# Centring a patch embedding through its weight: column sums taken on arrival, the token means made by a product of their own and added back at the end

## The chip, the cores and the metric

The kernel runs on one core of one Trainium2 chip. TensorE (PE) multiplies matrices into PSUM, VectorE (DVE), ScalarE (ACT) and GpSimd (POOL) do the elementwise work, and DMAs are issued from the queues of SyncE (SP) and ACT. Each engine works its own list in order, and semaphores join them. The metric is the device time in microseconds (us), lower is better.

## The reference

`x` is 16 images of 3x96x96, cut into 36 patches each: 576 tokens. D is 256.

```
h = patches(x) @ W.T + b                       # 768 -> 256
h = h + attn(layernorm(h))                     # one RWKV block: token shift, WKV scan, channel mix
h = h + ffn(layernorm(h))                      # 4-bit weights, 16-bit activations, gated, 768 wide

layernorm(x) = (x - mean(x)) / sqrt(var(x) + eps)        # over the 256 features
attn: h1 = layer_norm(x, ln1); k, v, r = mixes of h1 and its shift @ Wk, Wv, Wr
      x = x + (sigmoid(r) * wkv(k, v)) @ Wo.T; then the channel mix with Wkey, Wval, Wrec
```

## The kernel before

Features lie on the 128 partitions (two blocks, `FB`), tokens along the row, in two chunks `c` of 288 columns. Every engine's order is written out by hand. Each f32 product of 128x288 is two passes on PE in the trace, so its rows count twice the matmuls.

**Front.** SP issues the six pieces of chunk 0's patches, ACT the six pieces of the embedding weight `wtok` and then the small vectors `vecs`. PE runs nine products that only keep it busy (`warm`), then `embed_first`: 6 pieces by 2 output blocks. ACT and DVE evacuate one block each (`embed`, bias added). PE then takes the mean over features, a product with a matrix of 1/256 (`mean1`); DVE subtracts it (`deviation`, tile `dev`), ACT squares, PE makes the variance (`half_var`), ACT makes the inverse root (`rstd`), and DVE multiplies (`normalise`). Chunk 1's embedding fills PE between. Chunk 1's mean and variance stand between the heads of chunk 0.

**Middle.** For each chunk: shift and mix on DVE, `key_head`, `value_head` and `receptance_head` on PE, `key_out` on ACT, a small POOL addition, and then DVE's scans (`maxima` is the first) and elementwise work up to `rwkv`, whose result goes through `wkv_out`. While DVE works on chunk 0's scans, PE runs 28 warming products (`warm_wkv`). ACT's list there is `sigmoid_out(0, 0)`, `centre_out()` (four operations on the output weight `wo`), `key_out(1)`.

The embedding `h` keeps its mean. Because `wo` is centred, its own token mean is made apart by `out_means` on PE at about 93 us, evacuated into `lnr` (`out_mean`), and added to the result by `add_mean` near the end.

```
            def out_means(c):
                if c == 0:
                    pe.wait_ge(wo_mean_ready, FB)
                for k in range(FB):
                    last = pe.matmul(bank(OMB[c]), wo_mean[:, k, :], tmp[:, c, k, :],
                                     start=(k == 0), stop=(k == FB - 1))
                last.then_inc(omean_done, 1)
```

**Tail.** After the second layernorm the largest absolute value is spread over partitions (`spread_maxima`), the tokens are rounded (`x_q`, `x_hi`, `x_lo`), and `expand` makes gate and up products in tiles of six f16 passes.

Of the kernel before, what the change touches and what calls it, by code (L numbers as in the profile page):

```python
# [14 lines left out]
P = 128  # L15
# [6 lines left out]
WARM = 9  # L22
WARM_WKV = (12, 8, 8)
# [31 lines left out]
def build(nc, patches_d, vecs_d, wtok_d, wk_d, wv_d, wr_d, wo_d, wrec_d, wkey_d, wval_d, wgate_d, wup_d,  # L55
# [8 lines left out]
    with ctx:  # L64
# [28 lines left out]
        mean_w = sb("mean_w", P, P)  # L93
        eps1 = sb("eps1", P, 1)
# [64 lines left out]
        x_lo = sb("x_lo", P, CH, FB, CT, dtype=fp16)  # L159
        mx = sb("mx", P, 5, FK)  # L160
# [18 lines left out]
        wo_sum_ready, wo_shift_ready = sem("wo_sum_ready"), sem("wo_shift_ready")  # L179
        wo_mean_ready, wo_ready = sem("wo_mean_ready"), sem("wo_ready")  # L180
# [75 lines left out]
        TOKB, MEAN1, VAR1 = (0, 2), (4, 6), (6, 7)  # L256
# [5 lines left out]
        MEAN, VAR = (MEAN1, None, MEAN3), (VAR1, VAR2, VAR3)  # L262
# [83 lines left out]
        def _(act):  # L346
            for j in range(PIECES):
                act.dma_start(wtok[:, j, :], wtok_d[:, j, :]).then_inc(dma["in_wtok%d" % j], 16)
            act.dma_start(vecs[:, :, :], vecs_d).then_inc(dma["in_vecs"], 16)
# [3 lines left out]
            act.wait_ge(const_ready, 3)  # L353

            def embed(c, b):
                act.wait_ge(tok_done, FB * c + b + 1)
                act.activation(h[:, c, b, :], bank(TOKB[c] + b), ACT.Identity,
                               bias=tok_b[:, b:b + 1]).then_inc(h_ready, 1)

            def square(n, c):  # L360
                if (n, c) in HALVED:
                    act.wait_ge(dev_half_ready, HALVED.index((n, c)) + 1)
                    act.activation(sq[:, c, 0, :], dev[:, c, 0, :], ACT.Square).then_inc(sq_half_ready, 1)
                    act.wait_ge(dev_ready, CH * n + c + 1)
                    act.activation(sq[:, c, 1, :], dev[:, c, 1, :], ACT.Square).then_inc(sq_ready, 1)
                else:
                    act.wait_ge(dev_ready, CH * n + c + 1)
                    act.activation(cols(sq, c), cols(dev, c), ACT.Square).then_inc(sq_ready, 1)
# [120 lines left out]
            centre_out()  # L489
            key_out(1)  # L490
# [118 lines left out]
        def _(dve):  # L609
# [57 lines left out]
            def embed(c, b):  # L667
                dve.wait_ge(dma["in_vecs"], 16)
                dve.wait_ge(tok_done, FB * c + b + 1)
                dve.tensor_scalar(h[:, c, b, :], bank(TOKB[c] + b), tok_b[:, b:b + 1], None,  # L670
                                  ALU.add).then_inc(h_dve_ready, 1)

            def deviation(n, c):
                dve.wait_ge(mean_done, (0, None, CH)[n] + c + 1)
                if (n, c) in HALVED:
                    dve.tensor_tensor(dev[:, c, 0, :], h[:, c, 0, :], bank(MEAN[n][c]), ALU.subtract)\
                        .then_inc(dev_half_ready, 1)
                    dve.tensor_tensor(dev[:, c, 1, :], h[:, c, 1, :], bank(MEAN[n][c]), ALU.subtract)\
                        .then_inc(dev_ready, 1)
                else:  # L680
                    dve.tensor_tensor(cols(dev, c), cols(h, c), twice(bank(MEAN[n][c])), ALU.subtract)\
                        .then_inc(dev_ready, 1)
# [10 lines left out]
            def normalise(n, c):  # L693
                dve.wait_ge(rstd_ready, CH * n + c + 1)
                dst = (tmp, xv, dev)[n]
                dve.tensor_tensor(cols(dst, c), cols(dev, c), twice(lnr[:, c, 1 if n == 0 else 0, :]), ALU.mult)\
                    .then_inc(norm_ready, 1)

            def outer_norm(c):
                dve.wait_ge(rstd_ready, c + 1)  # L700
                dve.tensor_tensor(cols(x0, c), cols(dev, c), twice(lnr[:, c, 0, :]), ALU.mult)\
                    .then_inc(x0_ready, 1)
# [121 lines left out]

            dve.wait_ge(const_ready, 8)
            dve.wait_ge(dma["in_vecs"], 16)
# [11 lines left out]
            embed(0, 1)  # L838
            deviation(0, 0)
# [7 lines left out]
            deviation(0, 1)  # L847
# [54 lines left out]
            deviation(2, 0)  # L902
# [11 lines left out]
            deviation(2, 1)  # L914
# [43 lines left out]
            for c in range(CH):  # L958
                dve.wait_ge((xq_ready, xq_act_ready)[c], 1)
                dve.tensor_copy(cols(x_hi, c), cols(x_q, c)).then_inc(xhi_ready, 1)  # L960
                dve.wait_ge(xhi_ready, c + 1)
                dve.tensor_tensor(cols(x_lo, c), cols(x_q, c), cols(x_hi, c), ALU.subtract).then_inc(xlo_ready, 1)
# [111 lines left out]
        def _(pe):  # L1074
# [4 lines left out]

            def embed_first():  # L1080
# [30 lines left out]
            def key_head(c):  # L1111
# [4 lines left out]
                else:  # L1116
                    pe.wait_ge(ln_ready, 2 * CH)
# [12 lines left out]
            def receptance_head(c, m):  # L1130
                if c == 0:
                    pe.wait_ge(dma["in_wr"], 16)
                    pe.wait_ge(dev_ready, 1)
# [36 lines left out]
            def warm_wkv():  # L1170
                warm(WARM_WKV[0], 6)
                pe.wait_ge(weight_ready, 1)
                warm(WARM_WKV[1], 6)
                pe.wait_ge(den_ready, 1)
                warm(WARM_WKV[2], 6)

            def warm_mix():
                pe.wait_ge(dev_ready, CH + 1)
# [11 lines left out]

            def mean1(c):
                pe.wait_ge(h_ready, FB * c + 1)
                if c == 0:
                    half_mean(bank(MEAN1[0]), h, 0, 0)
                    pe.wait_ge(h_dve_ready, 1)
                    half_mean(bank(MEAN1[0]), h, 0, 1).then_inc(mean_done, 1)
                else:
                    pe.wait_ge(ln_ready, 2)
                    spread(bank(MEAN1[c]), h, c).then_inc(mean_done, 1)
# [70 lines left out]
            warm(9, 7)  # L1270
            embed_first()
            mean1(0)
# [4 lines left out]
            mean1(1)  # L1277
# [4 lines left out]
            receptance_head(0, 1)  # L1282
            warm_wkv()
# [151 lines left out]
```

## Time and profile before

| | us |
|---|---|
| median of three runs | 150.28 (149.94 to 150.38) |
| span of the profiled execution | 148.3 |
| PE busy | 128.8 (87%) |
| DVE busy | 120.2 (81%) |
| ACT busy | 84.3 (57%) |
| POOL busy | 22.9 (15%) |

The span runs from the first to the last instruction. No separate device time of the profiled execution is on record; the median lies 1.98 us above the span, which is what lies around it. The chain that ended last is PE 54%, DVE 26%, POOL 7%, ACT 6% and issue 4% of the span. A row of a timeline gives the start, the duration, engine, line, operation, output and inputs, count, and in brackets the idle time before it and who ended it.

### The profile page before, as it was taken

To read this page: it belongs to the slowest core of one execution; us is meant where nothing else is said; L and a number is where in the kernel's file an instruction comes from. 1 tells how busy PE (TensorE), PEld (TensorE's weight loads), DVE (VectorE), ACT (ScalarE), POOL (GpSimd) and SP (SyncE) were. 2 spreads that over 40 slices of the span, in tenths; PEclk is the share of its full clock that TensorE was granted. 3 is DMA by queue.
4 is the path that set the end of the run, shared out by engine and by line. 5 is a ranking of instruction groups with operands and counts; after the bars stand their busy time and mean duration, and the time that the engine had idled before them with its cause. 6 is when DMAs were issued, how large, how long until landed. Compare 5 with 4: busy or idle time off the path is not lost.

```text
span 148.3 us, 1983 instructions
## 1 busy us (share of the span) xinstructions
PE 128.8 (87%) x691; PEld 101.8 (69%) x691; DVE 120.2 (81%) x227; ACT 84.3 (57%) x161; POOL 22.9 (15%) x36
## 2 busy tenths in 40 slices
PE   6999989997699999999999998999998146676992
PEld 6867757895377677777777776678786036565781
DVE  0043598999999999689999969996589958999982
ACT  0312723875446869770578128966689597944400
POOL 3000000000000000000000000000069989750000
PEclk9999999999999999999999999999999855579999
DMA  4999993000000000000000000000000000000004
GB/s 142 335 379 420 426 411 139 0 0 0 0 2 0 7 0 0 0 0 0 0 0 4 0 0 0 0 4 2 0 0 0 0 0 4 0 0 0 0 0 159
DMA packets 4040, 9.03 MB, mean 61 GB/s; under 512 B 576, under 2 KB 2624, under 8 KB 3776
## 3 DMA queue, kind: packets, MB, share of 16 engines
q1 hardware_dynamic: 3024, 8.13, 14.4%
q10 hardware_dynamic: 1008, 0.80, 1.6%
q8 instruction: 5, 0.08, 0.2%
q14 instruction: 3, 0.02, 0.1%
HBM read 8.34 MB, written 0.59 MB: 60 GB/s over the span
## 4 chain that ended last, share of the span: by engine, by line
PE 54%; DVE 26%; POOL 7%; ACT 6%; issue 4%; DVEq 0%; POOLq 0%; ACTq 0%
PE ps L1077 16%; PE ps L1257 10%; PE ps L1339 4%; PE ps L1334 4%; PE ps L1335 4%; PE ps L1095 4%; PE ps L1086 4%; POOL arena L318 3%; PE ps L1168 3%; DVE mx L1019 3%; PE ps L1182 2%; POOL arena L326 2%; DVE arena L1023 2%; POOL arena L331 2%; DVE ffn_lo L659 2%
## 5 line engine op out<-in xcount | busy, mean ns | idle before, releaser
L1168 PE MATMUL ps<-mean_w 128*128 128x128 f32 x136 | 20.9, 319 | 3.8 <-POOL arena L342 1.4
L1168 PEld LDWEIGHTS ps<-mean_w 128*128 128x128 f32 x136 | 20.0, 232 | 5.0 <-POOL arena L342 1.8
L318 POOL TENSOR_SCALAR arena<-arena,fac 128x576 int16<-128x576 f32 x5 | 5.9, 1180 | 69.2 <-DVE fac L942 69.2
L1077 PE MATMUL ps<-xk,wkey 128*128 128x288 f32 x64 | 16.1, 407 | 0.0
L1257 PE MATMUL ps<-front,wval 128*128 128x288 f32 x64 | 16.0, 406 | 0.0
L1077 PEld LDWEIGHTS ps<-xk,wkey 128*128 128x128 f32 x64 | 12.1, 190 | 3.6 <-issue 0.4
L1257 PEld LDWEIGHTS ps<-front,wval 128*128 128x128 f32 x64 | 12.2, 190 | 3.4
L564 ACT ACTIVATE arena<-ps,wrow 128x288 f32<-128x288 f32 x24 | 11.6, 498 | 4.3 <-PE ps L1339 4.3
L1334 PE MATMUL ps<-x_hi,ffn_hi 128*128 128x288 f16 x48 | 12.7, 286 | 0.2 <-DVE x_hi L960 0.2
L1335 PE MATMUL ps<-x_hi,ffn_lo 128*128 128x288 f16 x48 | 12.7, 286 | 0.0
L463 ACT ACTIVATE front<-ps 128x288 f32<-128x288 f32 x16 | 6.6, 411 | 8.8 <-PE ps L1077 8.6
L1339 PE MATMUL ps<-x_lo,ffn_hi 128*128 128x288 f16 x48 | 9.8, 286 | 0.0
L1320 PE MATMUL ps<-ident,mx 128*128 128x128 f32 x5 | 1.9, 383 | 7.8 <-DVE mx L923 7.7
L827 DVE TENSOR_SCALAR floor<-vecs 128x2 f32<-128x2 f32 x1 | 0.2, 170 | 9.0 <-DMA vecs<-vecs_dram 9.0
L1334 PE MATMUL ps<-arena,ffn_hi 128*128 128x288 f16 x24 | 6.9, 286 | 0.5 <-DVE arena L1052 0.5
L1320 PEld LDWEIGHTS ps<-ident,mx 128*128 128x128 f32 x5 | 0.8, 153 | 9.3 <-DVE mx L923 9.3
L456 ACT ACTIVATE ffn_hi<-ps 128x512 f16<-128x512 f32 x9 | 4.8, 591 | 4.0 <-PE ps L1152 4.0
L1339 PE MATMUL ps<-arena,ffn_hi 128*128 128x288 f16 x24 | 6.9, 286 | 0.1
L1335 PE MATMUL ps<-arena,ffn_lo 128*128 128x288 f16 x24 | 6.9, 286 | 0.0
L1152 PE MATMUL ps<-ident,ffn_raw 128*128 128x128 f32 x36 | 6.2, 322 | 0.4 <-DVE ffn_lo L659 0.4
L968 DVE TENSOR_REDUCE mx<-arena 128x1 f32<-128x576 f32 x6 | 4.4, 751 | 2.6 <-ACT arena L564 2.5
L312 POOL TENSOR_TENSOR arena<-arena,floor 128x16 f32<-128x16 f32 x2 | 0.6, 290 | 36.9 <-ACT arena L395 36.9
(164 smaller groups left out, 314.4 us busy)
## 6 DMA issues: line engine op xcount, KB each, us to landing
wkey<-wkey_dram SPq DMA_DIRECT2D x1, 1024.0 KB, 10.4
wval<-wval_dram SPq DMA_DIRECT2D x1, 1024.0 KB, 12.4
front<-patches_dram SPq DMA_DIRECT2D x6, 144.0 KB, 4.1
front<-patches_dram SPq DMA_DIRECT2D x1, 864.0 KB, 6.3
front<-wtok_dram ACTq DMA_DIRECT2D x6, 128.0 KB, 4.2
ffn_raw<-wgate_dram SPq DMA_DIRECT2D x1, 768.0 KB, 8.4
ffn_raw<-wup_dram SPq DMA_DIRECT2D x1, 768.0 KB, 13.8
ffn_raw<-wdown_dram SPq DMA_DIRECT2D x1, 768.0 KB, 15.1
```

Source lines behind the costliest of these rows:

```text
L318: pool.tensor_scalar(dst[:, m, :], src[:, m, :], fac[:, i:i + 1], 0.0, ALU.mult, ALU.add)\
L463: act.activation(hidden[:, m, c * CT:(c + 1) * CT], bank(KEYB[m % 2]), ACT.Relu)\
L564: act.activation(dst[:, m, c * CT:(c + 1) * CT], bank(TILEB[(CH * m + c) % 6]), ACT.Copy, scale=wrow[:, i, m:m + 1]).then_inc(ready, 1)
L1077: last = pe.matmul(dst, w[:, k, m * P:(m + 1) * P], src[:, c, k, :], start=(k == 0), stop=(k == blocks - 1))
L1086: last = pe.matmul(bank(TOKB[0] + m), wtok[:, k, m * P:(m + 1) * P], patches[:, 0, k, :], start=(k == 0), stop=(k == PK - 1))
L1095: last = pe.matmul(bank(TOKB[c] + m), wtok[:, k, m * P:(m + 1) * P], patches[:, c, k, :], start=(k == 0), stop=(k == PK - 1))
L1152: last = pe.transpose(ps[:, WTB[g], j * P:(j + 1) * P], ffn_raw[:, i, (m * kb + k) * P:(m * kb + k + 1) * P], ident[:, :])
L1168: pe.matmul(ps[:, b, 0:P], mean_w[:, :], mean_w[:, :], start=True, stop=True)
L1257: last = pe.matmul(bank(VALB[c] + m), wval[:, k, m * P:(m + 1) * P], hidden[:, k, c * CT:(c + 1) * CT], start=(k == 0), stop=(k == HK - 1))
L1334: pe.matmul(dst, w[0][:, k, ws], hi(k, c), start=start and k == ks[0], stop=False)
L1335: pe.matmul(dst, w[1][:, k, ws], hi(k, c), start=False, stop=False)
L1339: last = pe.matmul(dst, w[0][:, k, ws], lo(k, c), start=False, stop=stop and k == ks[-1])
```

## The change

- SP's queue now carries the weight pieces, ACT's the patch pieces, with `vecs` behind the second patch piece.
- DVE takes each weight piece as it lands, sums each row over the 256 outputs, and rewrites the piece as 256 times itself minus that sum. PE waits for that, piece by piece, and for the mean of the bias (`bias_mean`, two products of one column), which stands before the fourth piece. The evacuations scale by 1/256 and add the centred bias, so `h` is centred as it is written.
- `mean1` and the first two `deviation`s are gone; squares and normalisations read `h`.
- The token means of the embedding are made from the weight's row sums: ACT fills `wtok_mean` with six copies of 128x128, PE runs `embed_mean`, 12 products, ACT evacuates them (`hmean_out`), and an identity product adds each to `out_means`.
- 28 warming products become 6, behind `embed_mean`; the nine at the start become seven. DVE's small preparations (`floor`, `wneg`, `wseg`) move behind the first evacuation.

```
+            def hmean_out(c):
+                act.wait_ge(hmean_done, c + 1)
+                act.activation(hmean[:, c, :], bank(HMEANB[c]), ACT.Identity, bias=tok_mean[:, 0:1])\
+                    .then_inc(hmean_ready, 1)
...
             sigmoid_out(0, 0)
             centre_out()
+            hmean_out(0)
+            hmean_out(1)
             key_out(1)
...
+            def centre_weights(j):
+                dve.wait_ge(dma["in_wtok%d" % j], 16)
+                dve.tensor_reduce(wtok_sum[:, j:j + 1], wtok[:, j, :], AX.X, ALU.add).then_inc(wtok_sum_ready, 1)
+                dve.wait_ge(wtok_sum_ready, j + 1)
+                dve.tensor_scalar(wtok[:, j, :], wtok[:, j, :], float(D), wtok_sum[:, j:j + 1], ALU.mult, ALU.subtract)\
+                    .then_inc(wtok_ready, 1)
...
+            def embed_mean(c):
+                if c == 0:
+                    pe.wait_ge(wtok_mean_ready, PK)
+                pe.wait_ge(ln_ready, 2 * (c + 1))
+                for k in range(PK):
+                    last = pe.matmul(bank(HMEANB[c]), wtok_mean[:, k, :], patches[:, c, k, :], start=(k == 0),
+                                     stop=(k == PK - 1))
+                last.then_inc(hmean_done, 1)
...
             def embed_first():
                 for k in range(PK):
-                    if k * PIECES % PK == 0:
-                        pe.wait_ge(dma["in_wtok%d" % (k * PIECES // PK)], 16)
-                        pe.wait_ge(dma["in_patch0_%d" % (k * PIECES // PK)], 16)
+                    if k == 3:
+                        bias_mean()
+                    pe.wait_ge(wtok_ready, k + 1)
+                    pe.wait_ge(dma["in_patch0_%d" % k], 16)
...
-                    pe.wait_ge(ln_ready, 2 * CH)
+                    pe.wait_ge(hmean_ready, CH)
                 pe.wait_ge(mix_ready, 3 * FB * c + FB)
                 project(wk, xk, KB, k_done, c)
...
             def warm_wkv():
-                warm(WARM_WKV[0], 6)
-                pe.wait_ge(weight_ready, 1)
-                warm(WARM_WKV[1], 6)
+                pe.wait_ge(kp_ready, 1)
                 pe.wait_ge(den_ready, 1)
-                warm(WARM_WKV[2], 6)
+                warm(WARM_WKV, 0)
...
                 for k in range(FB):
-                    last = pe.matmul(bank(OMB[c]), wo_mean[:, k, :], tmp[:, c, k, :],
-                                     start=(k == 0), stop=(k == FB - 1))
-                last.then_inc(omean_done, 1)
+                    pe.matmul(bank(OMB[c]), wo_mean[:, k, :], tmp[:, c, k, :], start=(k == 0), stop=False)
+                if c == 0:
+                    spread_maxima(0)
+                pe.matmul(bank(OMB[c]), ident[:, :], hmean[:, c, :], start=False, stop=True).then_inc(omean_done, 1)
```

PE, before, from the embedding of chunk 1 to the output product of chunk 0 (`front` holds patches and `wtok`; `wo` marks `wkv_out`):

```order
L1095 MATMUL ps<-front 128x288 x9
L1102 MATMUL ps<-h,mean_w 128x288 x2
L1077 MATMUL ps<-xk,wk 128x288 x4
L1077 MATMUL ps<-xv,wv 128x288 x4
L1102 MATMUL ps<-sq,mean_w 128x288 x2
L1077 MATMUL ps<-xr,wr 128x288 x4
L1168 MATMUL ps<-mean_w 128x128 x28
L1077 MATMUL ps<-xk,wk 128x288 x4
L1077 MATMUL ps<-tmp,wo 128x288 x4
```

PE, now, the same place (`front,ffn_lo` is `embed_mean`, whose weight lies in the room of `ffn_lo`):

```order
L1157 MATMUL ps<-front 128x288 x9
L1122 MATMUL ps<-xk,wk 128x288 x4
L1122 MATMUL ps<-xv,wv 128x288 x4
L1164 MATMUL ps<-sq,mean_w 128x288 x2
L1122 MATMUL ps<-xr,wr 128x288 x4
L1137 MATMUL ps<-front,ffn_lo 128x288 x12
L1230 MATMUL ps<-mean_w 128x128 x6
L1122 MATMUL ps<-xk,wk 128x288 x4
L1122 MATMUL ps<-tmp,wo 128x288 x4
```

The mean of chunk 1 is gone ahead of the key head, and twelve products of 288 columns and six warming ones stand where 28 warming ones stood.

ACT, before, from the sigmoid of chunk 0 to the key evacuation of chunk 1 (`arena<-ps 128x16x36`):

```order
L437 ACTIVATE arena<-arena 128x576
L405 ACTIVATE wo_mean<-mean_w,wo_sum 128x128
L407 ACTIVATE wo<-wo,wo_shift 128x256
L405 ACTIVATE wo_mean<-mean_w,wo_sum 128x128
L407 ACTIVATE wo<-wo,wo_shift 128x256
L395 ACTIVATE arena<-ps 128x16x36
```

ACT, now, the same place (`x_lo<-ps` is `hmean_out`, which writes into the room of `x_lo`):

```order
L465 ACTIVATE arena<-arena 128x576
L428 ACTIVATE wo_mean<-mean_w,wo_sum 128x128
L430 ACTIVATE wo<-wo,wo_shift 128x256
L428 ACTIVATE wo_mean<-mean_w,wo_sum 128x128
L430 ACTIVATE wo<-wo,wo_shift 128x256
L435 ACTIVATE x_lo<-ps,tok_mean 128x288 x2
L418 ACTIVATE arena<-ps 128x16x36
```

Two evacuations stand between the output weight and the key evacuation, and the key head of chunk 1 on PE waits for both.

PE, before, from the output means to the first gate product:

```order
L1214 MATMUL ps<-tmp,wo_mean 128x288 x2
L1320 MATMUL ps<-ident,mx 128x128
L1214 MATMUL ps<-tmp,wo_mean 128x288 x2
L1168 MATMUL ps<-mean_w 128x128 x3
L1334 MATMUL ps<-x_hi,ffn_hi 128x288
```

PE, now, the same place:

```order
L1264 MATMUL ps<-tmp,wo_mean 128x288 x2
L1371 MATMUL ps<-ident,mx 128x128
L1267 MATMUL ps<-x_lo,ident 128x288
L1264 MATMUL ps<-tmp,wo_mean 128x288 x2
L1267 MATMUL ps<-x_lo,ident 128x288
L1230 MATMUL ps<-mean_w 128x128 x3
L1385 MATMUL ps<-x_hi,ffn_hi 128x288
```

Both identity products stand behind the spreading of the maximum (`ident,mx`) and ahead of the first gate product.

## Rows read from the trace of the kernel before

**Rows 1.** The page: the span.

```profile
span 148.3 us, 1983 instructions
```

**Rows 2.** Timeline of the front, 1 to 17 us.

```profile
1.13 4.11 PE L1168 MATMUL ps<-mean_w 128*128 128x128 f32 x18 [1.13 <-POOL eps L299]
...
5.08 5.99 PE L1086 MATMUL ps<-front 128*128 128x288 f32 x24
...
10.68 0.50 ACT L357 ACTIVATE h<-ps,vecs 128x288 f32<-128x288 f32 x1 [1.58 <-PE ps L1086]
11.20 0.52 DVE L670 TENSOR_SCALAR h<-ps,vecs 128x288 f32<-128x288 f32 x1 [0.41 <-PE ps L1086]
...
11.23 1.29 PE L1182 MATMUL ps<-h,mean_w 128*128 128x288 f32 x4 [0.17 <-ACT h L357]
...
12.56 0.46 DVE L676 TENSOR_TENSOR dev<-h,ps 128x288 f32<-128x288 f32 x1 [0.84 <-PE ps L1182]
...
13.82 1.13 PE L1182 MATMUL ps<-sq,mean_w 128*128 128x288 f32 x4
...
14.99 0.50 ACT L373 ACTIVATE lnr<-ps,eps 128x288 f32<-128x288 f32 x1 [1.13 <-PE ps L1182]
...
16.63 0.76 DVE L696 TENSOR_TENSOR tmp<-dev,lnr 128x576 f32<-128x576 f32 x1 [3.25 <-ACT lnr L382]
```

**Rows 3.** DMA issues of ACT: first and last weight piece, vectors; us to landing.

```profile
front<-wtok_dram ACTq DMA_DIRECT2D x1, 128.0 KB, 2.9
...
front<-wtok_dram ACTq DMA_DIRECT2D x1, 128.0 KB, 5.1
vecs<-vecs_dram ACTq DMA_DIRECT2D x1, 12.0 KB, 5.3
```

**Rows 4.** Groups by form on DVE: busy us, mean ns of one.

```profile
L613 DVE TENSOR_REDUCE bmax<-ffn_raw 128x48 f32<-128x1536 f32 x3 | 5.2, 1748 | 0.0
...
L808 DVE TENSOR_REDUCE wo_sum<-wo 128x2 f32<-128x512 f32 x1 | 0.7, 681 | 0.0
L835 DVE TENSOR_SCALAR wseg<-wseg,wneg 128x288 f32<-128x288 f32 x2 | 0.7, 370 | 0.0
```

**Rows 5.** Timeline of the key head of chunk 0, 19 to 25 us.

```profile
19.75 0.95 DVE L712 SCALAR_TENSOR_TENSOR xk<-dm,vecs,hn 128x288 f32<-128x288 f32 x2
...
20.98 2.10 PE L1077 MATMUL ps<-xk,wk 128*128 128x288 f32 x8
...
23.12 0.65 ACT L395 ACTIVATE arena<-ps 128x576 f32<-128x576 f32 x1 [3.27 <-PE ps L1077]
...
24.26 1.39 DVE L718 TENSOR_TENSOR_SCAN arena<-wseg,arena 128x592 f32<-128x592 f32 x1 [0.39 <-POOL arena L312]
```

**Rows 6.** Timeline around the key head of chunk 1, 35 to 41 us.

```profile
35.42 0.76 DVE L776 SCALAR_TENSOR_TENSOR arena<-xr,arena 128x576 f32<-128x576 f32 x1
...
35.65 2.18 PE L1077 MATMUL ps<-xk,wk 128*128 128x288 f32 x8 [1.10 <-DVE xk L712]
...
36.21 0.69 ACT L437 ACTIVATE arena<-arena 128x576 f32<-128x576 f32 x1 [1.58 <-DVE arena L776]
...
38.18 0.63 ACT L395 ACTIVATE arena<-ps 128x576 f32<-128x576 f32 x1
...
39.93 1.39 DVE L718 TENSOR_TENSOR_SCAN arena<-wseg,arena 128x592 f32<-128x592 f32 x1
```

**Rows 7.** The chain that ended last: start, us, what.

```profile
48.56 12.08 PE ps L1077 x48
```

**Rows 8.** Timeline of PE, 94 to 97 us.

```profile
94.17 1.14 PE L1214 MATMUL ps<-tmp,wo_mean 128*128 128x288 f32 x4
95.15 0.83 PE L1168 MATMUL ps<-mean_w 128*128 128x128 f32 x6
96.19 0.28 PE L1334 MATMUL ps<-x_hi,ffn_hi 128*128 128x288 f16 x1 [0.21 <-DVE x_hi L960]
```

**Rows 9.** PE's idle stretch before 118.1, and its windows (length, busy PE, PEld, DVE, ACT, POOL; granted clock, DMA).

```profile
118.10 0.47 PE L1320 MATMUL ps<-ident,mx 128*128 128x128 f32 x1 [3.69 <-DVE mx L923]
...
116.00:117.00 1.00, 0.00 (x0) 0.00 (x0) 1.00 (x2) 0.54 (x1) 1.00 (x2) 1.00 0.00 0
117.00:118.00 1.00, 0.00 (x0) 0.00 (x0) 0.97 (x4) 0.24 (x1) 1.00 (x2) 0.82 0.00 0
```

More of the change, by code:

```diff
@@ L21 @@
 PK = PATCH // P
-WARM = 9
-WARM_WKV = (12, 8, 8)
+WARM = 7
+WARM_WKV = 6
 WARM_MIX = 7
@@ L93, in build @@
         mean_w = sb("mean_w", P, P)
+        wtok_sum = sb("wtok_sum", P, PK)
+        tok_c = sb("tok_c", P, FB)
+        tok_mean = sb("tok_mean", P, 1)
         eps1 = sb("eps1", P, 1)
@@ L159, in build @@
         x_lo = sb("x_lo", P, CH, FB, CT, dtype=fp16)
+        wtok_mean = ffn_lo[:, 0, :].bitcast(fp32).rearrange("p (k n) -> p k n", k=PK)
+        hmean = x_lo[:, :, :, :].rearrange("p c b t -> p (c b t)").bitcast(fp32).rearrange("p (c t) -> p c t", c=CH)
         mx = sb("mx", P, 5, FK)
@@ L353, in _ @@
             act.wait_ge(const_ready, 3)
+            for k in range(PK):
+                act.wait_ge(wtok_sum_ready, k + 1)
+                act.activation(wtok_mean[:, k, :], mean_w[:, :], ACT.Copy, scale=wtok_sum[:, k:k + 1])\
+                    .then_inc(wtok_mean_ready, 1)
+            act.wait_ge(tok_c_ready, 1)
             def embed(c, b):
                 act.wait_ge(tok_done, FB * c + b + 1)
-                act.activation(h[:, c, b, :], bank(TOKB[c] + b), ACT.Identity,
-                               bias=tok_b[:, b:b + 1]).then_inc(h_ready, 1)
+                act.activation(h[:, c, b, :], bank(TOKB[c] + b), ACT.Identity, bias=tok_c[:, b:b + 1],
+                               scale=1.0 / D).then_inc(h_ready, 1)
             def square(n, c):
-                if (n, c) in HALVED:
-                    act.wait_ge(dev_half_ready, HALVED.index((n, c)) + 1)
+                if (n, c) == (0, 0):
+                    act.wait_ge(h_ready, 1)
+                    act.activation(sq[:, c, 0, :], h[:, c, 0, :], ACT.Square).then_inc(sq_half_ready, 1)
+                    act.wait_ge(h_dve_ready, 1)
+                    act.activation(sq[:, c, 1, :], h[:, c, 1, :], ACT.Square).then_inc(sq_ready, 1)
+                elif n == 0:
+                    act.wait_ge(h_ready, 1 + FB)
+                    act.activation(cols(sq, c), cols(h, c), ACT.Square).then_inc(sq_ready, 1)
+                elif (n, c) in HALVED:
+                    act.wait_ge(dev_half_ready, HALVED.index((n, c)))
                     act.activation(sq[:, c, 0, :], dev[:, c, 0, :], ACT.Square).then_inc(sq_half_ready, 1)
-                    act.wait_ge(dev_ready, CH * n + c + 1)
+                    act.wait_ge(dev_ready, CH * (n - 1) + c + 1)
                     act.activation(sq[:, c, 1, :], dev[:, c, 1, :], ACT.Square).then_inc(sq_ready, 1)
                 else:
-                    act.wait_ge(dev_ready, CH * n + c + 1)
+                    act.wait_ge(dev_ready, CH * (n - 1) + c + 1)
                     act.activation(cols(sq, c), cols(dev, c), ACT.Square).then_inc(sq_ready, 1)
@@ L669, in embed, with centre_bias, deviation @@
                 dve.wait_ge(tok_done, FB * c + b + 1)
-                dve.tensor_scalar(h[:, c, b, :], bank(TOKB[c] + b), tok_b[:, b:b + 1], None,
+                dve.tensor_scalar(h[:, c, b, :], bank(TOKB[c] + b), 1.0 / D, tok_c[:, b:b + 1], ALU.mult,
                                   ALU.add).then_inc(h_dve_ready, 1)
[L673 to L676, printed above, removed]
+            def centre_weights(j):
[4 more added lines that the diff above has]
+                    .then_inc(wtok_ready, 1)
+            def centre_bias():
+                dve.wait_ge(tok_mean_done, 1)
+                dve.tensor_copy(tok_mean[:, :], ps[:, TOKMB, 0:1]).then_inc(tok_mean_ready, 1)
+                dve.wait_ge(tok_mean_ready, 1)
+                dve.tensor_scalar(tok_c[:, :], tok_b, tok_mean[:, 0:1], None, ALU.subtract).then_inc(tok_c_ready, 1)
+            def deviation(c):
+                dve.wait_ge(mean_done, c + 1)
+                if (2, c) in HALVED:
+                    dve.tensor_tensor(dev[:, c, 0, :], h[:, c, 0, :], bank(MEAN3[c]), ALU.subtract)\
                         .then_inc(dev_half_ready, 1)
-                    dve.tensor_tensor(dev[:, c, 1, :], h[:, c, 1, :], bank(MEAN[n][c]), ALU.subtract)\
+                    dve.tensor_tensor(dev[:, c, 1, :], h[:, c, 1, :], bank(MEAN3[c]), ALU.subtract)\
                         .then_inc(dev_ready, 1)
                 else:
-                    dve.tensor_tensor(cols(dev, c), cols(h, c), twice(bank(MEAN[n][c])), ALU.subtract)\
+                    dve.tensor_tensor(cols(dev, c), cols(h, c), twice(bank(MEAN3[c])), ALU.subtract)\
                         .then_inc(dev_ready, 1)
@@ L694, in normalise @@
                 dve.wait_ge(rstd_ready, CH * n + c + 1)
-                dst = (tmp, xv, dev)[n]
-                dve.tensor_tensor(cols(dst, c), cols(dev, c), twice(lnr[:, c, 1 if n == 0 else 0, :]), ALU.mult)\
+                dst, centred = ((tmp, h), (xv, dev), (dev, dev))[n]
+                dve.tensor_tensor(cols(dst, c), cols(centred, c), twice(lnr[:, c, 1 if n == 0 else 0, :]), ALU.mult)\
                     .then_inc(norm_ready, 1)
@@ L823, in channel_out @@
                 dve.tensor_tensor(h[:, c, b, :], h[:, c, b, :], xv[:, c, b, :], ALU.add).then_inc(h2_ready, 1)
+            for j in range(PK):
+                centre_weights(j)
+            centre_bias()
+            dve.wait_ge(tok_c_ready, 1)
+            embed(0, 1)
             dve.wait_ge(const_ready, 8)
-            dve.wait_ge(dma["in_vecs"], 16)
             dve.tensor_scalar(floor[:, :], first, 0.0, None, ALU.min).then_inc(floor_ready, 1)
@@ L846, in _ @@
             out_centre()
-            deviation(0, 1)
             maxima(0)
@@ L901, in _ @@
             row_scales(1)
-            deviation(2, 0)
+            deviation(0)
             round_weights(1)
@@ L913, in _ @@
             channel_out(1, 1)
-            deviation(2, 1)
+            deviation(1)
             normalise(2, 0)
@@ L1078, in product, with bias_mean @@
                 return last
+            def bias_mean():
+                pe.wait_ge(dma["in_vecs"], 16)
+                for b in range(FB):
+                    last = pe.matmul(ps[:, TOKMB, 0:1], mean_w[:, :], tok_b[:, b:b + 1], start=(b == 0),
+                                     stop=(b == FB - 1))
+                last.then_inc(tok_mean_done, 1)
+            def embed_mean(c):
+                if c == 0:
+                    pe.wait_ge(wtok_mean_ready, PK)
+                pe.wait_ge(ln_ready, 2 * (c + 1))
+                for k in range(PK):
+                    last = pe.matmul(bank(HMEANB[c]), wtok_mean[:, k, :], patches[:, c, k, :], start=(k == 0),
+                                     stop=(k == PK - 1))
+                last.then_inc(hmean_done, 1)
             def embed_first():
                 for k in range(PK):
-                    if k * PIECES % PK == 0:
-                        pe.wait_ge(dma["in_wtok%d" % (k * PIECES // PK)], 16)
-                        pe.wait_ge(dma["in_patch0_%d" % (k * PIECES // PK)], 16)
+                    if k == 3:
+                        bias_mean()
+                    pe.wait_ge(wtok_ready, k + 1)
+                    pe.wait_ge(dma["in_patch0_%d" % k], 16)
                     for m in range(FB):
@@ L1189, in half_var @@
                 half_mean(bank(VAR[n][c]), sq, c, 1).then_inc(var_done, 1)
[L1191 to L1199, printed above, removed]
             def var1():
@@ L1268, in mean3 @@
                     last.then_inc(mean_done, 1)
-            warm(9, 7)
+            warm(WARM, 7)
             embed_first()
-            mean1(0)
             embed(1, 0, 0, 3)
@@ L1282, in _ @@
             receptance_head(0, 1)
+            embed_mean(0)
+            embed_mean(1)
             warm_wkv()
```

32 lines of the change are left out of this document (17 added, 15 removed).

## The prediction

> **What bounds the kernel now.** I read the page for the span [rows 1], then the chain that ended last, then the timelines of the places where the change stands. In the front the chain goes PE, ACT, PE, DVE, ACT, PE, ACT, DVE, and nothing else lies beside it: the twelve embedding products run without a gap from 5.08 to 11.07, two evacuations follow, then mean, subtraction, square, variance, inverse root, and DVE multiplies at 16.63 [rows 2]. The warming products ended as the embedding began, so PE, not the data, set that beginning: the first weight piece was issued at 0.74 and landed 2.9 later, at 3.6 [rows 3]. From the first scan at 24.26 [rows 5] to the residual behind the scan at 39.93 [rows 6] DVE sets the pace and hardly idles. From 48.56 PE sets it, in one unbroken run of projections and channel mix [rows 7]. At 96.19 the chain passes into PE's gate products, which ran from then on with no gap [rows 8]. Up to there no transfer and no clock drop holds anything: a shift of the scan at 39.93 travels through all of it to the end.
>
> **Terms of the front.** *Weight centring.* A DVE reduction of 512 columns took 0.681 and of 1536 1.748 [rows 4]: 1.04 ns a column and 0.15 fixed, so 0.41 for 256. The scaling is nearest to the tensor_scalar of 288 columns, 0.370 [rows 4]; I take 0.35, bounded by 0.17 (the fixed cost, as small ones show) and 0.37. With two handovers of about 0.04 a piece costs 0.84. The pieces landed between 3.6 and 8.2 (last issue 3.1, 5.1 to landing [rows 3]), 0.92 apart on the average, so DVE keeps up. First piece ready at about 4.5, last at 9.05. The queues carry the same loads exchanged, so I leave the landings where they are.
>
> *Embedding.* A pass of the 24 starts 0.245 after the one before ((11.07 less 0.16 of tail, less 5.08) / 24 [rows 2]). The warming passes, with 128 columns, started 0.21 apart in the front [rows 2], but six of them later took only 0.83 in all [rows 8]: PE is at the lower level (1.2 GHz) for its first microseconds, whatever the granted clock says. PE now begins at 4.55 instead of 5.08, the first half microsecond at half pace: minus 0.53, plus 0.25. The bias mean adds four short passes, 0.11 to 0.21 each, I take 0.45 in all. The third piece may cost a wait of 0.1. Sum: +0.05 or so (0.53 less 0.25, 0.45 and a share of 0.1, within the error); the products end issuing at 11.0 against 10.96. Bounds: -0.3 if the clock is already up and nothing waits, +0.8 if pieces come 0.1 later each and the bias mean is at the slow pace.
>
> *Means and subtractions gone.* Before, the evacuation on ACT came at 10.68 and the variance products at 13.82 [rows 2]. Now ACT squares its own block right behind its evacuation (0.50 each), DVE evacuates at 11.25, and the second square is done by 12.3. PE has chunk 1's first three products in between, six passes, 1.47: variance starts at 12.5, where the squares no longer hold it. From there 1.17 to the logarithm and 1.64 to the normalisation [rows 2] give 15.3 against 16.63: **1.33 gained.** DVE's small preparations, 1.5 in all, lie between 11.8 and 15.3 where DVE waits anyway; without that cover they would cost their 1.5. `tok_c` is ready near 9.6, and ACT needs it at 10.7. The twelve copies and sums for the means (six of 0.4 on ACT) fall in ACT's idle time before 10.7.
>
> *Key head of chunk 0.* It started at 20.98, 0.28 after the mix ended at 20.70 [rows 5], because `mean1(1)` was still on PE. That is gone, so it starts at about 0.15 after the mix: 0.12 more. The scan at 24.26 comes at 22.8, **1.45 gained**. `deviation(0, 1)` saved nothing of its own: DVE sat idle 0.39 after it, waiting for that key [rows 5].
>
> **The middle, where the gain goes.** The 12 products of `embed_mean`, 24 passes of 0.245, take 5.9 on PE where 28 warming ones stood; they begin at 26.4 and end at 32.3, six warming ones follow, to 33.7. Nobody but `hmean_out` waits for them. But `hmean_out` stands on ACT behind the sigmoid and `centre_out`, and the key head of chunk 1 waits for it, since its banks are those of the means. In the clock of the trace before: the sigmoid started at 36.21, released by DVE's operation at 35.42, and `centre_out` was over at 38.18 [rows 6]. Two evacuations of 128x288 from PSUM take 0.40 and 0.50 (two of this kind start 0.40 apart, one lasts 0.50 [rows 2]): 39.08. PE starts the key head at 39.2, where before it was at 35.65 [rows 6]. From its start to ACT's key evacuation takes 2.14, and from there to the scan 1.14 [rows 5], I take 1.2 as POOL was slower for chunk 1: the scan can begin at 42.55 instead of 39.93 [rows 6], **2.6 later**. Behind it on DVE stand the residual, the second maxima and the whole of chunk 1; behind the key head on PE stands `wkv_out(0)`, which ends at 43.3, before the residual needs its second block, 43.9. So all of it moves. Less the 1.45 gained, the scan is late by **1.15**, and with it the run at 48.56 [rows 7]. Bounds: 2.3 to 2.8 for the stall, 0.6 to 1.75 for the gain.
>
> **The output means.** Two identity products, four passes of 0.245, are 0.98, but the one of chunk 1 and that of chunk 0 both stand behind the spreading transpose. Before, `out_means(1)` started at 94.17, the warming ones at 95.15, their last pass gave way at about 95.82, and PE then waited 0.21 to 96.19 for `x_hi` [rows 8]. Now the start of the warming ones is 94.17 + 0.49 + 1.47 = 96.13, plus 0.67 for them: 96.8. **0.6 lost** (0.98 less 0.37 of slack, bounds 0.5 and 0.75). DVE's new wait in front of `x_lo` ends at 94.8 and 96.3, ahead of its turn, and costs nothing.
>
> **Sum.** -1.45 + 2.6 + 0.6 = +1.75. 148.3 becomes 150.05 [rows 1]. The median stands 1.98 above that span, so 152.05; I say 152.1.
>
> **Rivals.**
>
> *A. The clock falls.* PE is then idle from 33.9 to 37.75 (39.2 less 1.45), 3.85 long. In the trace before PE sat idle for 3.69 up to 118.10, and the granted clock was 1.00 in 116 to 117 and 0.82 in 117 to 118, on its way to the lower level [rows 9]. If the same happens here, the eight passes of the key head take 3.9 instead of 1.96, all on the path, and `wkv_out(0)` may be slow as well and then hold the residual by another microsecond: +1.9 to +3.0, or 154.0 to 155.1. Against it: the fall needs a stretch of rest at the right moment, and the work here ends and begins close to that limit. The Trainium skill, "TensorE: Matmul & The Clock Gate", section "HAM oscillation", says that an idle gap between bursts of products puts the gate back to half rate, and the next burst starts cold. The row agrees for a gap of 3.69; for one at this place no run here shows it. Chance 0.24.
>
> *B. The front is later than I have it.* The vectors now go out as the third issue of ACT's queue; before, as the seventh, they took 5.3 [rows 3]. Were they to take as long from 1.7, they would land at 7.0 and PE needs them at 7.6; a landing at 8.9 as before would hold PE by 1.3. So would DVE's scaling if a piece cost over 1.0. Either gives 152.4 to 153.4. Chance 0.08.
>
> *C. The gain survives (other side).* If the evacuated means were there by the time that the mix of chunk 1 is done, the key head would start 1.45 earlier like the rest and hide behind DVE's `numerator` and `rwkv`, as it did before. Then the sum is -1.45 + 0.6: 149.4. The point that decides: ACT's second `hmean_out` must end at least 2.6 before my 39.08. Against it stands ACT's order, in which both follow the sigmoid, which needs DVE's operation of 35.42 [rows 6]. For it, only an error in my reading of what waits. Chance 0.07.
>
> *D. The lateness is made good before PE's run.* I take every step between the scan of chunk 1 and 48.56 as rigid. If other waits end last there, all of the 1.15 could vanish, which leaves 150.9 (-1.15 on 152.05), and with the stall at its lower bound too 150.2 to 151.2. Against it: DVE hardly idles there. Chance 0.08.
>
> **How the numbers follow.** My sum has a chance of 0.53, with a range of its own of 151.2 to 152.9 (the terms' bounds, not all at one end). A 0.24, B 0.08, C 0.07, D 0.08. The range for 8 in 10 leaves out C, the lower part of D and the upper third of A, some 0.18: 150.5 to 154.7. A measurement of this kernel tells 0.3% (0.45 us) from no change. Below 149.83 lies C: 0.07. Within 0.45 on either side (149.83 to 150.73): the larger part of D and the edges of C and of my sum, 0.07. Slower: 0.86.
>
> **What the profile of the changed kernel would show.** Embedding products ending near 11.1; DVE's normalisation at 15.3; the first scan at 22.8; an idle PE from 33.9 to 37.75, ended by ACT's evacuation of the means; DVE idle for over 2 us before its scan of chunk 1, which starts at 41.1; PE's run from 49.7; the first gate product 0.6 closer to the means' products, near 97.9. I am wrong if the key head of chunk 1 doesn't wait for the means, if DVE isn't idle before 41, or if the granted clock falls below 1.00 near 37.

## The result and the profile after

| | before | after |
|---|---|---|
| median of the runs, us | 150.25 (149.94 to 150.38) | 154.69 (154.26 to 155.13) |
| ratio to before, 95% interval | | 1.028 (1.0238 to 1.0322) |
| span of the profiled execution | 148.3 | 153.2 |
| its device time | not on record | 155.09 |
| mean granted clock of PE | 0.954 | 0.933 |

The change cost 4.4 us where the sum of the prediction had 1.75. That it would be slower, and the wait for the means in the middle, were forecast; the fall of TensorE's clock in that wait was named as rival A, but the sum put nothing for it. The 154.69 lies at the very edge of the range given, 150.5 to 154.7. A run more than 1.5% above the fastest of its kernel is called slow, and the ratios in this document leave such runs out. From the page of the changed kernel, the span and the row of the granted clock in 40 slices:

```profile
span 153.2 us, 1958 instructions
...
PEclk9999999999569999999999999999999955569999
```

The clock row shows a dip in slices 11 and 12, 38 to 46 us, which the kernel before doesn't have; the one in slices 33 to 36 it shares. Timeline of the changed kernel, front:

```profile
4.28 4.49 PE L1148 MATMUL ps<-front 128*128 128x288 f32 x12
...
8.61 0.50 PE L1128 MATMUL ps<-vecs,mean_w 128*128 128x1 f32 x4
...
8.97 3.16 PE L1148 MATMUL ps<-front 128*128 128x288 f32 x12
...
11.74 0.50 ACT L372 ACTIVATE h<-ps,tok_c 128x288 f32<-128x288 f32 x1 [2.27 <-PE ps L1148]
...
16.30 0.76 DVE L739 TENSOR_TENSOR tmp<-h,lnr 128x576 f32<-128x576 f32 x1 [1.82 <-ACT lnr L405]
```

Against [rows 2], the embedding starts 0.80 earlier but in two halves, and the first takes 4.49 for the same number of passes that the second does in 3.16: its first five or six passes started 0.48 apart, the later ones 0.24. From ACT's evacuation to the normalisation it is 4.56 instead of 5.95, as worked out; but the evacuation came at 11.74 and not 10.7, so 0.33 is left of the 1.33. The first scan, by the same timeline:

```profile
23.86 1.39 DVE L761 TENSOR_TENSOR_SCAN arena<-wseg,arena 128x592 f32<-128x592 f32 x1 [0.98 <-POOL arena L321]
...
35.80 0.68 ACT L465 ACTIVATE arena<-arena 128x576 f32<-128x576 f32 x1 [1.59 <-DVE arena L819]
...
37.77 0.87 ACT L435 ACTIVATE x_lo<-ps,tok_mean 128x288 f32<-128x288 f32 x2
...
38.70 4.21 PE L1122 MATMUL ps<-xk,wk 128*128 128x288 f32 x8 [3.99 <-ACT x_lo L435]
...
42.70 3.07 PE L1122 MATMUL ps<-tmp,wo 128*128 128x288 f32 x8
...
42.94 0.65 ACT L418 ACTIVATE arena<-ps 128x576 f32<-128x576 f32 x1 [4.30 <-PE ps L1122]
...
44.00 1.39 DVE L761 TENSOR_TENSOR_SCAN arena<-wseg,arena 128x592 f32<-128x592 f32 x1 [4.38 <-POOL arena L321]
```

PE sat idle 3.99 until ACT had evacuated the means, and then took 4.21 for what took 2.18 before [rows 6]; DVE sat idle 4.38 for the scan behind it. Windows of the changed kernel (length, busy PE, PEld, DVE, ACT, POOL; granted clock, DMA):

```profile
36.00:37.00 1.00, 0.00 (x0) 0.00 (x0) 0.96 (x2) 1.00 (x3) 0.00 (x0) 1.00 0.00 0
37.00:38.00 1.00, 0.00 (x0) 0.00 (x0) 1.00 (x3) 1.00 (x4) 0.00 (x0) 0.91 0.00 0
38.00:39.00 1.00, 0.30 (x1) 0.31 (x2) 1.00 (x3) 0.64 (x2) 0.00 (x0) 0.50 0.00 0
...
44.00:45.00 1.00, 1.00 (x4) 0.67 (x3) 1.00 (x1) 0.00 (x0) 0.00 (x0) 0.68 0.00 0
```

The granted clock fell just before 38, in the idle stretch, to the lower level (1.2 GHz), and came back past 44, with the key head and about half of `wkv_out` done. Last, PE at the output means:

```profile
97.20 1.14 PE L1264 MATMUL ps<-tmp,wo_mean 128*128 128x288 f32 x4
98.29 0.32 PE L1371 MATMUL ps<-ident,mx 128*128 128x128 f32 x1
98.45 0.65 PE L1267 MATMUL ps<-x_lo,ident 128*128 128x288 f32 x2
98.93 1.13 PE L1264 MATMUL ps<-tmp,wo_mean 128*128 128x288 f32 x4
99.90 0.65 PE L1267 MATMUL ps<-x_lo,ident 128*128 128x288 f32 x2
100.39 0.83 PE L1230 MATMUL ps<-mean_w 128*128 128x128 f32 x6
101.06 0.29 PE L1385 MATMUL ps<-x_hi,ffn_hi 128*128 128x288 f16 x1
```

The idle time of [rows 8] before the first gate product is gone, so PE's own work is what ends last there.

Three marks in every trace split the span: the start of DVE's scan of chunk 0, of its scan of chunk 1, and of the first gate product. The table holds all profiled executions of this study, each stretch being the difference of two starts:

| kernel | to scan 0 | scan 0 to scan 1 | to gate product | to the end | span |
|---|---|---|---|---|---|
| before | 24.26 | 15.67 | 56.26 | 52.11 | 148.3 |
| after | 23.86 | 20.14 | 57.06 | 52.14 | 153.2 |
| early_means | 22.87 | 15.67 | 56.85 | 52.11 | 147.5 |
| fill_gap | 24.08 | 18.13 | 56.85 | 52.14 | 151.2 |
| no_warm4 | 22.96 | 18.98 | 56.37 | 52.09 | 150.4 |
| front_nine | 23.48 | 19.00 | 56.95 | 52.17 | 151.6 |
| early_no_warm4 | 23.87 | 15.68 | 56.25 | 52.5 | 148.3 |
| front_alone | 23.18 | 15.67 | 56.24 | 52.11 | 147.2 |
| before_no_fill | 24.88 | 16.65 | 56.26 | 52.11 | 149.9 |
| before_queues | 24.18 | 15.67 | 56.24 | 52.11 | 148.2 |

For the changed kernel: -0.40 + 4.47 + 0.80 + 0.03 = 4.9, its whole lateness.

### The profile page after: what moved, and what is told of

Same layout as the page of the kernel before. It is cut to its first block, busy times and chain, and to the rows that moved or that the text cites. A ratio compares the mean times of both kernels' runs of the same rounds, so it can differ in the third digit from the quotient of the medians.

```text
span 153.2 us, 1958 instructions
## 1 busy us (share of the span) xinstructions
PE 131.9 (86%) x667; PEld 103.7 (68%) x667; DVE 123.7 (81%) x238; ACT 87.1 (57%) x169; POOL 22.8 (15%) x36
## 4 chain that ended last, share of the span: by engine, by line
PE 57%; DVE 23%; ACT 8%; POOL 7%; issue 3%; DVEq 0%; POOLq 0%; ACTq 0%
PE ps L1122 20%; PE ps L1308 10%; PE ps L1148 5%; PE ps L1390 4%; PE ps L1386 4%; PE ps L1385 4%; POOL arena L327 3%; DVE mx L1064 3%; PE ps L1230 3%; DVE bmax L643 2%; POOL arena L335 2%; DVE arena L1068 2%; POOL arena L340 2%; PE ps L1242 1%; PE ps L1264 1%
## 5 line engine op out<-in xcount | busy, mean ns | idle before, releaser
L1230 PE MATMUL ps<-mean_w 128*128 128x128 f32 x88 | 15.3, 342 | 3.8 <-POOL arena L351 1.4
L1230 PEld LDWEIGHTS ps<-mean_w 128*128 128x128 f32 x88 | 14.5, 252 | 4.7 <-POOL arena L351 1.8
L1122 PE MATMUL ps<-xk,wk 128*128 128x288 f32 x16 | 6.4, 561 | 5.6 <-ACT x_lo L435 4.0
L1122 PEld LDWEIGHTS ps<-xk,wk 128*128 128x128 f32 x16 | 4.0, 260 | 7.4 <-ACT x_lo L435 4.2
L1148 PE MATMUL ps<-front 128*128 128x288 f32 x24 | 7.7, 477 | 0.0
L761 DVE TENSOR_TENSOR_SCAN arena<-wseg,arena 128x592 f32<-128x592 f32 x2 | 2.8, 1392 | 5.4 <-POOL arena L321 5.4
## 6 DMA issues: line engine op xcount, KB each, us to landing
ffn_raw<-wdown_dram SPq DMA_DIRECT2D x1, 768.0 KB, 15.3
```

Of the source, the lines that this page charges most:

```text
L1122: last = pe.matmul(dst, w[:, k, m * P:(m + 1) * P], src[:, c, k, :], start=(k == 0), stop=(k == blocks - 1))
L1148: last = pe.matmul(bank(TOKB[0] + m), wtok[:, k, m * P:(m + 1) * P], patches[:, 0, k, :], start=(k == 0), stop=(k == PK - 1))
L1230: pe.matmul(ps[:, b, 0:P], mean_w[:, :], mean_w[:, :], start=True, stop=True)
```

## The experiments

Ratios are to the kernel before on the same chip. That kernel's own runs went from 149.98 to 151.42 (median 150.23) beside the first four experiments and from 150.07 to 151.81, with one at 153.51 (median 150.94), beside the second four, so a median of one group isn't compared with one of the other.

**early_means.** The evacuation of the means goes ahead of the sigmoid.

```
             soft_neg(0)
+            hmean_out(0)
+            hmean_out(1)
             sigmoid_out(0, 0)
             centre_out()
-            hmean_out(0)
-            hmean_out(1)
```

> The changed kernel with the two evacuations of the embedding means moved on ACT from behind centre_out to ahead of sigmoid_out(0, 0), where ACT sat idle 1.6 us in the changed kernel's trace. Theory (the place in ACT's order makes the stall, and the stall makes the clock fall): the key head of chunk 1 starts at about 35.2 instead of 38.7, at full rate, DVE's scan of chunk 1 at 39.5 instead of 44.0, so 4.3 to 4.5 us less than the changed kernel: 150.0 to 150.6. Rival (the embed_mean products themselves or the cold front cost the time): under 1.5 us come back, 153.2 or more.

Measured: 150.09, ratio 0.9961 (0.9928 to 0.9994); mean granted clock 0.954 in all ten runs. Its timeline:

```profile
33.12 0.89 ACT L435 ACTIVATE x_lo<-ps,tok_mean 128x288 f32<-128x288 f32 x2
...
34.26 2.18 PE L1122 MATMUL ps<-xk,wk 128*128 128x288 f32 x8 [0.55 <-DVE xk L755]
34.81 0.69 ACT L465 ACTIVATE arena<-arena 128x576 f32<-128x576 f32 x1 [0.80 <-DVE arena L819]
...
38.54 1.38 DVE L761 TENSOR_TENSOR_SCAN arena<-wseg,arena 128x592 f32<-128x592 f32 x1
```

The key head waits for DVE's mix again and starts at full rate, and the stretch between the scans is 15.67, as before to the last digit. So all 4.47 us of it came from ACT's order, and the twelve products themselves cost nothing there.

**fill_gap.** The wait stays, PE is kept busy through it.

```
-WARM_WKV = 6
+WARM_WKV = 22
```

> The changed kernel with 22 instead of 6 warming products behind embed_mean, so that PE is busy until about 38.2 us; the wait for the means stays. Theory (rival A of the prediction came true: wait 2.6 us and clock fall about 1.7 us): granted clock stays 1.00, key head takes 2.2 instead of 4.2 us, scan of chunk 1 about 2.0 earlier; time 152.6 to 153.1. Rival (the clock fall is off the path, and the wait alone costs 4 us): no change, 154.3 to 155.1.

Measured: 153.04, 154.44, 152.11 and 154.55, all at a mean granted clock of 0.955. The ratio, 1.0155 (1.0104 to 1.0206), counts the first and the third; the median of all four is 153.74. The times alone don't tell the theory from the rival, so the trace has to. Timeline and windows:

```profile
4.44 2.21 PE L1148 MATMUL ps<-front 128*128 128x288 f32 x8
...
5.57 0.35 DVE L707 TENSOR_SCALAR front<-front,wtok_sum 128x256 f32<-128x256 f32 x1
...
7.78 1.21 PE L1148 MATMUL ps<-front 128*128 128x288 f32 x4 [1.14 <-DVE front L707]
...
37.99 0.87 ACT L435 ACTIVATE x_lo<-ps,tok_mean 128x288 f32<-128x288 f32 x2
...
38.91 2.21 PE L1122 MATMUL ps<-xk,wk 128*128 128x288 f32 x8 [0.42 <-ACT x_lo L435]
...
41.16 0.65 ACT L418 ACTIVATE arena<-ps 128x576 f32<-128x576 f32 x1 [2.30 <-PE ps L1122]
...
42.21 1.39 DVE L761 TENSOR_TENSOR_SCAN arena<-wseg,arena 128x592 f32<-128x592 f32 x1 [2.38 <-POOL arena L321]
```

```profile
37.00:38.00 1.00, 1.00 (x12) 1.00 (x11) 1.00 (x3) 1.00 (x4) 0.00 (x0) 1.00 0.00 0
...
39.00:40.00 1.00, 1.00 (x5) 0.79 (x6) 0.83 (x2) 0.00 (x0) 0.00 (x0) 1.00 0.00 0
```

The clock stays at 1.00, the key head takes 2.21, and the scans are 18.13 apart. That is the wait by itself, 18.13 - 15.67 = 2.46. The rest of the changed kernel's stretch, 20.14 - 18.13 = 2.01, is the clock's. The rival, a fall that lies off the path, is out. The first three rows belong to the front and are taken up in the account of the prediction.

**no_warm4.** Three warming products less before the gate products.

```
-WARM4, WARM5, WARM6 = 3, 12, 6
+WARM4, WARM5, WARM6 = 0, 12, 6
```

> The changed kernel without the three warming products between the output means and the first gate product. Theory (the identity products of the means have made PE late there by 0.59 us, and the warming products are 0.67 of that path): the first gate product comes 0.5 to 0.6 earlier, time 154.1 against 154.7. Rival (x_hi or x_lo would hold PE instead): within 0.2 us of the changed kernel.

Measured: 152.31 to 154.41, ratio 1.0199 (1.0139 to 1.0259). The time alone is too spread to judge by; the marks are not. The clock fell here too, so the comparison is with `front_nine`, whose scans are as far apart: 56.37 against 56.95, 0.58 less. The theory holds.

Its trace also shows that the fall isn't the same each time:

```profile
37.79 3.06 PE L1122 MATMUL ps<-xk,wk 128*128 128x288 f32 x8 [3.99 <-ACT x_lo L435]
```

```profile
38.00:39.00 1.00, 1.00 (x5) 0.79 (x5) 0.71 (x2) 0.00 (x0) 0.00 (x0) 1.00 0.00 0
39.00:40.00 1.00, 1.00 (x4) 0.72 (x3) 0.00 (x0) 0.00 (x0) 0.00 (x0) 0.50 0.00 0
```

The idle stretch is 3.99, as in the changed kernel, but the key head began at full rate and the clock fell at 39.0, 1.2 us into it. The key head took 3.06 instead of 4.21, and the scans are 18.98 apart: 18.98 - 18.13 = 0.85 for the clock instead of 2.01.

**front_nine.** Nine warming products at the start.

```
-WARM = 7
+WARM = 9
```

> The changed kernel with nine instead of seven warming products at the start. Theory 1 (the late rise of PE's rate in the front of the changed kernel, near 6.9 us against 4.9, comes of less work before it): the rise is back near 5, embedding ends 0.5 to 1.0 us earlier, 153.7 to 154.2. Theory 2 (the moment of the rise differs from run to run whatever is issued): the same two levels as the changed kernel, 154.3 and 155.1, or 0.2 more since the two extra products now push the embedding back to 5.1.

Measured: 153.42, 154.57, 155.04 and 153.25, ratio 1.0268 (1.0206 to 1.033). Inconclusive on the front: the median lies between the theories, and the two levels, 1.5 apart, go with the fall in the middle. In this trace the clock fell at 39.5, 1.2 us into the key head, which took 3.08; the scans are 19.00 apart, and the mean granted clock is 0.944. The two faster runs have 0.944, the two slower 0.932 and 0.933, as the trace of the changed kernel has where the clock fell ahead of the key head. `no_warm4` parts in the same way: 152.31 and 152.79 at 0.943, 153.44 and 154.41 at 0.932 and 0.933. For the runs without a kept trace this is read from the mean alone. In the trace of `front_nine` the first half of the embedding took 3.19, all at full rate, but began at 5.14, so scan 0 came at 23.48.

**early_no_warm4.** Both cures: the evacuation ahead of the sigmoid, and no warming products before the gate products.

> Both cures together: the means evacuated ahead of sigmoid_out(0, 0), and no warming products between the output means and the first gate product. Theory (each is on the path by itself: 4.3 us and 0.5 us): 149.5 to 149.8, faster than before by 0.3 to 0.5%. Rival (with the means early, x_hi is what ends last before the gate products, so the second cure gives nothing): 150.1 as with the means early alone.

Measured: 149.35, ratio 0.9868 (0.9833 to 0.9903), so it beats the kernel before. Four of the five runs are counted; with the fifth, 151.73, and all of the kernel before, the means are 0.8% apart. Its timeline at the last identity product:

```profile
95.24 0.65 PE L1267 MATMUL ps<-x_lo,ident 128*128 128x288 f32 x2
95.34 0.31 DVE L1004 CAST x_hi<-x_q 128x576 f16<-128x576 int16 x1
...
95.80 0.28 PE L1385 MATMUL ps<-x_hi,ffn_hi 128*128 128x288 f16 x1
```

The gate products start right behind the two identity passes (0.49 of pace), and `x_hi`, done at 95.65, is ready 0.15 earlier: both end nearly together. The stretch to the gate product is 56.25, that of the kernel before, against 56.85 with the warming products. The 0.6 is there and the rival is out.

**front_alone.** The centred front with no means added back, so the mean of the embedding is missing from the result. The 28 warming products and the old waits stand again (not in the lines shown).

```
-            hmean_out(0)
-            hmean_out(1)
...
-            embed_mean(0)
-            embed_mean(1)
...
-                pe.matmul(bank(OMB[c]), ident[:, :], hmean[:, c, :], start=False, stop=True).then_inc(omean_done, 1)
```

> The changed kernel without the embedding means: embed_mean, hmean_out and the identity products are left out, so the mean of the embedding is missing from the result; the 28 warming products and the old waits stand there again. It measures the centred front by itself. Theory (front gains 1.45 by the prediction's working where PE's rate rises near 5 us, 0.4 where it rises near 7): between 148.7 and 149.8, in two levels or spread about 1 us. Rival (the centring costs as much as it saves, and the 1.4 us seen in one trace is chance): 150.0 to 150.4.

Measured: 149.05, ratio 0.9859 (0.9826 to 0.9893), 1.4% less than the kernel before. Four of the five runs are counted; with the fifth, 151.12, and all of the kernel before, the means are 1.1% apart. In its trace scan 0 stands at 23.18, and behind it nothing differs from before (15.67, 56.24, 52.11). With both cures the means come nearly free: 149.35 and 149.05, medians of the same group, with the ratios' intervals almost the same.

**before_no_fill.** The kernel before with no warming products in the middle.

```
-            warm_wkv()
             key_head(1)
```

> The kernel before without its 28 warming products, so that PE is idle from 27.9 to 35.65 us and nothing else changes. Theory (idle PE falls to the lower level, and the next products pay): granted clock 0.5 from about 31 on; the key head of chunk 1 takes 4.2 instead of 2.2, the residual behind wkv_out comes 1.5 to 2.5 later; 151.7 to 152.7. Rival (a fall of the clock here is hidden by DVE's work, which has 1.8 us of cover before its scan of chunk 1): under 0.5, 150.2 to 150.7.

Measured: 151.66 beside 150.94 for the kernel before, ratio 1.0034 (1.0008 to 1.0061). Timeline and window:

```profile
36.26 4.18 PE L1077 MATMUL ps<-xk,wk 128*128 128x288 f32 x8 [7.71 <-DVE xk L712]
40.24 2.19 PE L1077 MATMUL ps<-tmp,wo 128*128 128x288 f32 x8
```

```profile
33.00:34.00 1.00, 0.00 (x0) 0.00 (x0) 1.00 (x3) 0.10 (x1) 0.00 (x0) 0.78 0.00 0
...
40.00:41.00 1.00, 1.00 (x4) 0.83 (x4) 0.63 (x2) 0.52 (x1) 0.00 (x0) 0.80 0.00 0
```

The clock fell and the key head took 4.18, but the scans are only 0.98 further apart, and the whole cost 0.3%. Both of my expectations missed in part: the fall is real, and half of it is hidden by DVE's work ahead of the scan; `wkv_out` already ran at full rate, so my second microsecond didn't come. A fall that slows the key head by as much (4.21) costs 2.01 in the changed kernel. That the wait for the means has used up the cover there is my reading: DVE sat idle 2.38 before the scan even at full rate, in `fill_gap`.

**before_queues.** Only the exchange of the queues, and the vectors moved up.

> The kernel before with the two queues exchanged and the vectors moved behind the second patch piece, nothing else. Theory (pieces land as they did, and PE has them before it needs them): 150.0 to 150.4, the same. Rival (the exchange makes the later pieces land later, as the fourth weight piece at 7.1 in the changed kernel's trace hints): embedding products with a gap of 0.3 us or more, 150.6 or more.

Measured: 150.97, ratio 1.0003 (0.9976 to 1.0029). The embedding took 6.11 for 5.99, and all marks are within 0.1 of the kernel before. In this kernel the exchange does nothing to the time. It isn't without effect on the data, though: the third patch piece, now behind `vecs`, landed at 6.7 and not at 5.6, just as PE came to it. The Trainium skill, "Trainium Kernel Development and Optimization", section "Key Constraints", says that the queues of SP, ACT and POOL run on the same 16 DMA engines, so that issuing from several saves the issuing time alone. A ratio of 1.0003 for loads exchanged between two queues is in line with that.

## Why the prediction was wrong

*The front.* Forecast 1.45 gained at scan 0. One trace shows it in this size: `early_means` has its normalisation at 15.31 and its scan at 22.87, where 15.3 and 22.8 were said. But the changed front reached scan 0 at 22.87, 22.96, 23.18, 23.86, 23.87 and 24.08 in the six traces with seven warming products, and the old one at 24.18, 24.26 and 24.88 in its three. The means are 23.5 and 24.4. Two terms were mis-sized. I had taken the 0.5 us that PE works at the slow rate from one trace. In the changed kernel's own trace it lasted into the embedding's sixth pass (4.49 against some 3.1 for twelve at full rate).

The other is the sentence that leaves the landings where they are. The third patch piece now goes out behind `vecs`, at 2.1 instead of 1.6, and landed at 6.3 to 7.6 in the traces with the new front, against 5.6 in the trace before; at full rate PE wants it near 6.4 (the eighth pass began at 6.24 in `fill_gap`). In `fill_gap` it landed 5.5 after its issue, at 7.6, and PE waited 1.14 for it, to 7.78. The row names DVE, but DVE had rewritten the third weight piece by 5.92. The issue of the patch piece in `fill_gap`, with its time to landing:

```profile
L357 ACTq DMA_DIRECT2D front<-patches_dram x1: 453/453/453, 2.1 to 2.1; - x1
...
DMA to landing us min/median/max: 5.5/5.5/5.5
```

So a front whose passes run at full rate early runs into this landing instead. It is of rival B's kind, a front held by data that comes late, though B looked at other pieces. No run sends `vecs` behind the third patch piece, so how much that would give back isn't shown.

By the traces the front gains about 1 us on the average. By the runs it isn't settled: `front_alone` is 1.9 below its group's kernel before, of which its trace shows 1.08, and `early_means`, which still has the 0.59 of the output means, is only 0.14 below its own.

*Centring a piece.* 0.41 and 0.35 forecast; 0.42 and 0.35 measured. *Bias mean:* 0.45; from 8.61 to 8.97, 0.36.

*The wait for the means.* 2.6 forecast, 2.46 by `fill_gap`. The working from ACT's order holds.

*The clock.* This step failed: the sum put the fall of the clock at nothing. I gave it, as rival A, a chance of 0.24, since an idle stretch of 3.69 had been followed by a fall in one row [rows 9] and I held that to depend on its moment. All twelve runs of the three kernels that have this gap (the changed one, `no_warm4`, `front_nine`) show a mean granted clock of 0.932 to 0.944, against 0.953 to 0.955 in every run of the kernel before that has its clock on record. The gap was 3.99 in each of the three traces, and the lower level came every time. (One of the changed kernel's own four runs, 154.26, has 0.944 like the traces of the cheaper fall.) What did depend on the moment is the price. In the changed kernel's trace the clock fell ahead of the key head, and it cost 2.01 between the scans, within A's 1.9 to 3.0, and 0.21 more behind them (57.06 against 56.85). In the two other traces it fell 1.2 us into the key head and cost 0.85 and 0.87, under A's lower bound. With A taken as the forecast, the sum is -1.45 + 2.6 + 1.9 + 0.6 = 3.65, or 153.9.

The Trainium skill, "TensorE: Matmul & The Clock Gate", section "HAM oscillation", puts a gap between bursts down as a return to half rate, with the next burst starting cold. The windows at 37 to 39 of the changed kernel agree. In `no_warm4` and `front_nine` the next burst started at full rate, so there the measurement differs.

*The output means.* 0.6 forecast, 0.59 measured (56.85 less 56.26).

*The sum.* On the profiled executions: front -0.40 for -1.45, wait 2.46 for 2.6, clock 2.2 for nothing, output means 0.59 for 0.6. So 2.2 of the missing 3.15 (4.9 less 1.75) is the clock, and 1.05 the front. The forecast of a slower kernel held, that of its size did not. The recorded 152.05 should read 152.03 (150.05 + 1.98); nothing hangs on it. Rivals C and D found nothing for them: with the wait in place no lateness was made good.

What stays open: what sets the moment at which PE's rate rises in the first microseconds, which `front_nine` didn't separate from chance; what sets the moment of the fall in the middle, before the key head or within it; and how much the front gains by itself.

## What to carry to other kernels

When work is put into an idle place of one engine, look where its result is collected: here the products were free, and their two evacuations, behind the sigmoid and four more operations in ACT's order, cost 4.5 us in one trace and 3.3 in two others. If a change takes away products that only kept TensorE busy and puts a wait there, reckon the next burst at half rate as part of the forecast, and ask how much cover is left behind it: a key head slowed to 4.2 us cost 0.98 in the old kernel and 2.01 in the changed one. If a change reorders the loads, follow each piece to its landing: one piece, issued 0.5 us later, landed 0.7 to 2.0 us later here. Warming products are on the path as soon as real ones fill the slack ahead of them.

## What the runs showed that I had not expected

The granted clock of the first microseconds is shown as 1.00 in every trace while twelve passes take 4.49 instead of 3.1; only the durations show the slow rate. And the kernel before, whose first four runs lay within 0.44 us, spread over 1.4 us beside the first four experiments. Where a trace shows such a difference between executions it is the front: the kernel before and `before_queues` repeat each other's stretches behind scan 0 to 0.02, and `early_means` and `early_no_warm4`, 1.00 apart at scan 0, are 0.01 apart in the next stretch. One trace differs in the tail as well: `early_no_warm4` took 52.5 behind its first gate product where all others took 52.09 to 52.17, and its granted clock fell twice there, where theirs fell once:

```profile
PEclk9999999999999999999999999999999655995999
```

Why it did isn't known.
